# Reordering the second convolution and the ropes of an attention stage: outer inputs, last weights and the query turn

### What is the reference?

```python
def _rope(x, cos, sin):
    x1, x2 = (x[..., ::2], x[..., 1::2])
    out = jnp.stack([x1 * cos - x2 * sin, x1 * sin + x2 * cos], axis=-1)
    return out.reshape(x.shape)

def _l2norm(x):
    n = jnp.sqrt(jnp.sum(x * x, axis=-1, keepdims=True))
    return x / jnp.maximum(n, 1e-12)
...
    q = _causal_conv1d(_causal_conv1d(q, qc1_w, qc1_b, N_HEADS), qc2_w, qc2_b, 1)
    k = _causal_conv1d(_causal_conv1d(k, kc1_w, kc1_b, N_KV), kc2_w, kc2_b, 1)
...
    q = _l2norm(q)
    k = _l2norm(k) * key_temp
...
    q = _rope(q, cos, sin)
    k = _rope(k, cos, sin)
```

### What does the change do?

Of the eight outer inputs, three are formed ahead of the key rope as before; the other five are formed one by one inside it instead of behind it. The first four query units go ahead of the last four weights' sums, which then follow each other. A query unit's turn on VectorE comes two units behind its measure instead of one, and the list gets one more step to drain.

```diff
@@ -580,7 +580,7 @@
             late_rot = core.sem("a_late_rot")
             rope_done = core.sem("a_rope_done")
 
-            NK = NT
+            NK, AHEAD = NT, 3
             IN0, OUT1, IN1 = QT, 2 * QT, 3 * QT
             groups = [(0, 0, 0, BANK, 0), (0, 1, 0, BANK, 4), (1, 1, 0, BANK, 4), (1, 0, 0, BANK // 2, 0), (1, 0, BANK // 2, BANK, 4)]
             PHASES = (1, 0, 3, 2)
@@ -640,12 +640,10 @@
 
             def schedule(sums, outer_t, inner_t, weights, rope_k, store, evict, rope_q):
 
-                for c in range(3):
+                for c in range(AHEAD):
                     outer_t(c)
                 sums()
                 rope_k()
-                for c in range(3, QT):
-                    outer_t(c)
                 inner_t(0)
                 weights(8)
                 inner_t(1)
@@ -659,23 +657,20 @@
                     weights(r)
                 evict(0)
                 evict(1)
-                rope_q(0)
-                weights(28)
-                rope_q(1)
-                weights(29)
-                for v in range(2, 5):
+                for v in range(4):
                     rope_q(v)
-                weights(30)
-                rope_q(5)
-                weights(31)
+                for r in WEIGHTS[12:]:
+                    weights(r)
+                rope_q(4)
                 store(1)
-                rope_q(6)
-                rope_q(7)
+                for v in range(5, 8):
+                    rope_q(v)
                 for g in range(2, 5):
                     evict(g)
                     for v in range(4 * g, 4 * g + 4):
                         rope_q(v)
                 rope_q(NQ)
+                rope_q(NQ + 1)
 
             def nothing(*_):
                 return
@@ -917,14 +912,16 @@
                                 measure(u)
                             if u >= 1:
                                 turn(u - 1)
+                            if u < QT - AHEAD:
+                                outer_t(AHEAD + u)
                             if u < NK:
                                 scale_k(u)
 
                     def rope_q(v):
                         if v < NQ:
                             measure(NK + v)
-                        if v >= 1:
-                            turn(NK + v - 1)
+                        if v >= 2:
+                            turn(NK + v - 2)
 
                     schedule(sums, outer_t, inner_t, weights, rope_k, nothing, evict, rope_q)
 
@@ -973,7 +970,7 @@
                     def rope_q(v):
                         if v < NQ:
                             square(NK + v)
-                        if v >= 1:
+                        if 1 <= v <= NQ:
                             scale_q(NK + v - 1)
 
                     schedule(nothing, nothing, nothing, nothing, rope_k, store, evict, rope_q)
```

### What does the profiler show before the change?

How to read it: one execution, slowest core, us unless ns; L and a number is a source line. 1 busy time by engine, 2 the same in 40 slices (tenths; PEclk the granted TensorE clock), 3 DMA queues, 4 the chain that set the end, 5 groups by cost and what they waited for, 6 DMA issues and landing times. The chain is left out here.

```text
span 2598.5 us, 38041 instructions
## 1 busy us (share of the span) xinstructions
PE 2396.1 (92%) x12772; PEld 1795.4 (69%) x12772; DVE 1804.2 (69%) x3357; ACT 1477.4 (57%) x2980; POOL 1454.6 (56%) x1265
## 2 busy tenths in 40 slices
PE   7899848998999699999999999999999999999967
PEld 5553334444887578878878878878878878787753
DVE  3259554776336887787786786886887777778775
ACT  3400337563221768677676676686686676776713
POOL 2030363453003276867866866867778678778652
PEclk9999978998999899999999999999999999999989
DMA  4034201002100633333343243343343252352300
GB/s 172 14 95 127 88 1 65 1 1 72 51 33 33 185 111 113 122 123 119 107 130 119 92 126 116 114 134 110 100 143 113 87 160 90 99 170 91 104 20 33
DMA packets 147029, 245.58 MB, mean 95 GB/s; under 512 B 28055, under 2 KB 50581, under 8 KB 146581
## 3 DMA queue, kind: packets, MB, share of 16 engines
q1 hardware_dynamic: 146837, 243.15, 29.8%
HBM read 235.23 MB, written 7.34 MB: 93 GB/s over the span
## 5 line engine op out<-in xcount | busy, mean ns | idle before, releaser
L2123 ACT ACTIVATE mix<-mix,sc 128x128 f32<-128x128 f32 x1024 | 310.7, 389 | 3.1 <-DMA sc<-head_scal 2.9
L2293 DVE SCALAR_TENSOR_TENSOR feat<-ps,chan,feat 128x511 f32<-128x511 f32 (+2 forms) x384 | 283.6, 738 | 1.8
L2454 POOL TENSOR_TENSOR xend<-xdt,sc 128x384 f32<-128x384 f32 x128 | 106.8, 834 | 317.3 <-DVE xdt L2256 317.3
L98 PE MATMUL ps<-xt_hi,w_in_hi 128*128 128x512 f32 x640 | 267.2, 417 | 11.7 <-DVE featc L2293 3.6
L2282 DVE TENSOR_TENSOR mix<-mix,cb 128x512 f32<-128x512 f32 x256 | 270.4, 1061 | 1.2 <-ACT mix L2129 1.2
L100 PE MATMUL ps<-xt_hi,w_in_lo 128*128 128x512 f32 x640 | 253.7, 396 | 0.0
L99 PE MATMUL ps<-xt_lo,w_in_hi 128*128 128x512 f32 x640 | 253.7, 396 | 0.0
L2470 POOL TENSOR_TENSOR w_in_lo<-w_in_raw,w_in_hi 128x512 fp32r<-128x512 f32 x158 | 211.8, 1341 | 61.6 <-ACT w_in_hi L2078 61.6
L2327 DVE TENSOR_TENSOR y_lo<-y,y_hi 128x512 fp32r<-128x512 f32 x128 | 184.5, 1441 | 81.3 <-ACT y_hi L2139 81.0
L98 PE MATMUL ps<-xt_hi,w_g_hi 128*128 128x512 f32 x512 | 212.5, 415 | 3.2 <-DVE feat L2293 3.2
L1970 PE MATMUL ps<-w_o_hi,y_hi 128*128 128x512 f32 x512 | 207.4, 405 | 7.9 <-DVE y_lo L2327 4.4
(11 more groups left out here) (327 smaller groups left out, 5953.4 us busy)
## 6 DMA issues: line engine op xcount, KB each, us to landing
mix<-row_cum SPq DMA_DIRECT2D x128, 512.0 KB, 5.7
w_in_raw<-in_w_conv_in SPq DMA_DIRECT2D x160, 256.0 KB, 3.3
w_g_raw<-in_w_gate_in SPq DMA_DIRECT2D x128, 256.0 KB, 3.4
ecb<-row_ecum SPq DMA_DIRECT2D x256, 96.0 KB, 3.3
w_o_raw<-in_w_out SPq DMA_DIRECT2D x64, 256.0 KB, 3.0
w<-in_w_c2q SPq DMA_DIRECT2D x19, 768.0 KB, 4.3
w<-in_w_c2q SPq DMA_DIRECT2D x13, 512.0 KB, 3.7
f_w_int<-in_w_gate SPq DMA_DIRECT2D x11, 256.0 KB, 2.6
```

What stands on the lines that cost most here:

```text
L98: pe.matmul(out, a_hi, b_hi, start=(n == 0), stop=False)
L2123: last = act.activation(m, m, ACT.Relu, bias=sc[:, b, CUM, z, 2 * i + e:2 * i + e + 1], scale=-1.0)
L2293: dve.scalar_tensor_tensor(out=to, in0=ps[:, j % 2, 0:S - back], scalar=chan[:, bb % B, j, K1 - 1 - back:K1 - back], in1=to, op0=ALU.mult, ...
```

### What were the times without the change?

| | before |
|---|---|
| time, median of 3 runs | 2601.31 us (2598.89 to 2604.6) |
| profiled execution, its time | 2600.28 us |
| its span | 2598.5 us |
| PE, busy share of the span | 92% |
| DVE, busy share | 69% |
| ACT, busy share | 57% |
| POOL, busy share | 56% |
| stage of the change, start to last turn | 126.4 to 389.56 us |

### What was expected?

Between 126 and 390 us one long VectorE sequence was taken to set the end. Three terms, 7.6, 14.7 and 15.8 plus 7, sum to 45; less 8 given back leaves 37, so 2564 us, range 2553 to 2580.

### What happened to the run time?

Faster: a run takes 1.4% less time than it did.

| | before | after |
|---|---|---|
| time, median | 2602.46 us (4 runs, 2598.89 to 2604.6) | 2565.81 us (4 runs, 2565.19 to 2566.62) |
| ratio to before, 95% interval | | 0.9861 [0.9844, 0.9878] |
| span of the profiled execution | 2598.5 us | 2564.6 us |
| stage of the change: first key matmul to first copy of the next stage | 126.39 to 389.89 = 263.50 us | 126.82 to 352.68 = 225.86 us |
| TensorE idle at the end of the stage | 37.29 us | 18.85 us |

The kernel became 36.65 us faster. The stage itself is 37.6 us shorter in the profile, so the whole gain comes from it. From here on "the stage" is this stretch, read in one profiled execution of each kernel.

A forecast was written before the change was run, and what follows sets the result against it.

The forecast's parts named there:

- The outer inputs behind the key rope hold TensorE up, and through a buffer also VectorE: First term, outer items: TensorE's 5.74 wait plus 1.9 of slower pace go, freeing the weights' buffer earlier; 7.6 us.
- The inputs lengthen the key rope: Key rope on VectorE: five inputs of about 1.3 each lengthen it by 4 us, but are there before TensorE asks.
- Three query units move into the wait of 15.24: Second term, VectorE's wait for the last weights: three wide units of period 4.90 move into it; 14.7 us.
- GpSimd's idle time disappears and its 3.15 of work becomes the period: Third term, the query units' lag: GpSimd's 1.75 idle goes; 15.8 us for nine wide units, 7 for eight half-width ones.
- the forecast's opposite: VectorE and GpSimd slow each other; longer key rope and query-rope drain outweigh waits returned; near 2610 us, chance of slower 0.02.
- 8 us are given back: Deduction from the sum: VectorE, once ahead, waits for TensorE, and overlapping rotations of both engines slow each other; 8 us.
- VectorE waits at the third and fifth passes: Once ahead, VectorE waits for TensorE's third and fifth inner passes; part of the 8 us given back.

### Why was the prediction right?

The forecast was 2564 us, 37 us less; measured were 2565.81, 36.65 less. The kernel became faster mainly because the turn now follows two units behind the measure: with that part alone it took 2574.33 us, 28 less than before, since the period of a query unit of 8 heads fell from 4.90 to 3.43 us. Forming the outer inputs earlier takes 8.8 to 9.0 us off the stage in any company, and the new order, on top of the other two parts, only 1.9.

- **The outer inputs behind the key rope hold TensorE up, and through a buffer also VectorE: 7.6 us.** Right in kind, and a little small: alone this part shortened the stage by 8.8 us. TensorE's wait of 5.74 went, and with it the time at the lower clock behind the wait (granted 0.50 and then 0.72, against 1.00). The forecast spread this slow pace over all 36 records behind the wait and counted 24 of them, 1.9 us. The lower clock was over at 176 us, well before the sixth item ended, so all of the loss counts: 18.51 us for the 36 records, less 36 x 0.432 at the later pace, is 2.96, and with the wait 8.7. With all eight inputs ahead of the key rope the stage was the same within 0.2 us, so it is TensorE's release that counts and not the filling of gaps in the rope.
- **The inputs lengthen the key rope by an estimated 4 us, which costs nothing.** Right. From turn to turn of the key rope it takes 4.34 instead of 3.48 us where an input lies between (four times), the rope ends 3.5 us later, and VectorE still waits 4.02 us for the weights behind it, instead of 9.70.
- **Three query units move into the wait of 15.24: 14.7 us.** Right alone (13.5 us off the stage) and almost nothing in the company of the others: put back to the old order, the changed kernel takes 2566.24 us, and its stage is 1.9 us longer. Units made shorter by the lag no longer fill the wait: 5.48 and 1.10 us for weights are left of it, and VectorE, early at TensorE's third inner pass, waits another 5.54 us there. With the order alone none of these three waits is there.
- **GpSimd's idle time disappears and its 3.15 of work becomes the period; 22.8 us in all.** The mechanism is right: between wide units GpSimd is without a gap. The period came out at 3.43, since multiplications of the two engines hold each other up: GpSimd's second takes 0.99 instead of 0.73 us, VectorE's second 0.96 instead of 0.42. With one of GpSimd's multiplications moved to VectorE the period fell to 2.71 us and nothing was stretched. So the engines did slow each other, as the forecast's opposite, near 2610 us, had it, but by 0.28 us a unit. The term was counted for nine wide units and eight of half width only, as the other three were to lie in the wait for weights. Alone the lag took 26.8 us off the stage. Up to the first unit of half width 19.5 had been won, over eleven steps from unit to unit: 1.5 in a plain step, 1.4 to 3.0 where weights or results lie between. The half units, whose period fell from 3.06 to 1.98, and the end gave the other 7.3. On top of the other two parts it was worth 15.2 (241.10 to 225.86).
- **8 us are given back to new waits for TensorE and to multiplications that overlap.** Right in part, and too small a number: the three parts alone save 8.8 + 13.5 + 26.8 = 49.1 us of the stage, together 37.6, so some 11.5 overlap. All of it lies between order and lag, which together save 28.8 for 40.3. The forecast had the wait at TensorE, 5.54 us, but not the 6.6 us that the shorter units leave of the wait for weights. The terms had been added up to 45 and not 49, so the two errors nearly cancelled. That the total is closer than its terms was luck.
- **VectorE waits at the third and fifth passes.** At the third it did (5.54). At the fifth it did not: TensorE was done at 333.83, and VectorE, busy with results and rope since the third pass with no wait above 0.62, came to it at 337.19.

### What carries over to other kernels?

When a unit goes round several engines, set the lists so that the step that waits for the round trip comes a unit later, until one engine has no gap; here that took 1.47 us off each wide unit. Price such parts together: two that act on the same stretch need not add up (here 13.5 and 26.8 us made 28.8), and a run of each part alone and of the whole without each part shows which one carries the gain. A late input of TensorE costs the wait, the slow clock behind it and the buffer's reload that hangs on the item (a wait of 5.74 us cost 8.8 here), so form it before it is asked for, wherever that fits.

### What did the runs show of the hardware?

- Two multiplications, one on VectorE and one on GpSimd, each with both operands in on-chip memory, did not run side by side at full speed: VectorE's of 0.42 us became 0.96 and ended 0.28 after GpSimd's, GpSimd's of 0.73 became 0.99. The Trainium skill, SBUF — State Buffer, "SBUF: two separate sides", says that for such instructions the two engines share a port pair as a lock held for the whole instruction, for which the later one waits; these rows agree. They do not agree for the power: GpSimd's power of 1.81 us, 8 elements in each partition, ran from 297.94 on, and a subtraction and an addition of VectorE with two such operands each, at 298.29, took their ordinary 0.76 us together.
- The last stage, far from the change, took between 81.0 and 85.8 us with the same instructions, at granted clocks between 0.91 and 0.74 in its second 20 us, a mean of the two levels (1.2 GHz is 0.50, 2.4 GHz 1.00). What sets the clock there is not shown; stages that began 0.1 to 0.3 us apart, counted from the start of the program, took 81.0 and 85.8 us, and 85.7 and 82.0.
- Two profiles of the changed kernel, whose stage took 225.86 us in both, were 2566.34 and 2560.95 us long. Differences of a few microseconds between kernels here have to be read from the stage, not from the whole.
